# Layer 3 of a four-layer kernel: routing six of eight experts by rows, with two computed for every token

## What was changed

Experts 0 and 1 are computed for all tokens as before. For the other six, each token's one or two choices are counted: VectorE ranks the logits, TensorE multiplies the 0/1 choices by a triangular and an all-ones matrix (`place_chosen`, between the second and the third projection), and VectorE makes a row number for each choice, each expert's rows starting at a multiple of 128. GpSimd scatters the normalised rows to DRAM by indirect DMA (8 of them), reads 13 tiles of 128 rows back, and reads for each tile the weights of the expert that owns it (512 KB, a ring of 5). TensorE transposes the tiles and runs up and down products of 128 rows; the results go to DRAM, 8 indirect DMAs gather them per token, and VectorE mixes them by weight. Rows for choices of experts 0 and 1 fall into spare tiles, cleared in the first layers. The choosing now stands ahead of the rotations on VectorE, the two dense experts ahead of the scores, the gate ahead of head 12.

```diff
+CHOICES = 2
+DENSE = 2
+ROUTED = E - DENSE
+TILES = (CHOICES * S + ROUTED * (P - 1)) // P
+SPARE = NT * DENSE
...
# layers_0_and_1, SyncE: the DRAM rows cleared
+                sp.dma_start(kept.by_tile(kept.routed_dram)[:, 0:TILES, :], beside[:, 0:P].unsqueeze(1).to_broadcast([P, TILES, P])).then_inc(cleared, 16)
+                sp.dma_start(kept.by_tile(kept.expert_dram)[:, TILES:, :], beside[:, 0:P].unsqueeze(1).to_broadcast([P, SPARE, P])).then_inc(cleared, 16)
...
# layer2, loads for layer 3: 2 MB of up weights become 1 MB of two experts
-        weights3 = [(kept.wup[:, e, :], w["L3_upT"][:, e, :]) for e in range(E)] + [(kept.rw[:, :], w["L3_ffn_router_w"]),
+        weights3 = [(kept.rw[:, :], w["L3_ffn_router_w"]),
+                    (kept.above[:, :], w["L3_above"]), (kept.every[:, :], w["L3_every"]),
+                    (kept.dense[:, :, :], w["L3_experts"][0:DENSE * P, :].rearrange("(e p) f -> p e f", p=P)),
...
# layer3, the plan
-        moe = [("up", e, c) for e in range(2) for c in range(FC)] + [("down", 0, t) for t in range(NT)]
-        for e in range(2, E):
-            moe += [("up", e, c) for c in range(FC)] + [("down", e - 1, t) for t in range(NT)]
-        first, last_of = 4 * FC, len(moe) - 2 * FC - 1
+        moe = [("turn", 0), ("up", 0)]
+        for j in range(1, TILES):
+            if j % NT == NT - 1 and j // NT + 1 < BATCHES:
+                moe.append(("turn", j // NT + 1))
+            moe.append(("up", j))
+            moe.append(("down", j - 1))
+        moe.append(("down", TILES - 1))
+        before_low = len(moe) - 5
+        for n in range(ITEMS):
+            plan.append(("score", n))
+            plan += moe[before_low * n // ITEMS:before_low * (n + 1) // ITEMS]
+        plan += [("turn_low", 0)] + moe[before_low:]
...
# SyncE
-                sp.dma_start(wdown[:, :, :], w["L3_downT"]).then_inc(down_loaded, 16)
+                for b in range(BATCHES - 2):
+                    sp.wait_ge(*made_kept.at(b + 1))
+                    send_made(b)
...
# GpSimd
+                def read_experts(j):
+                    if j >= RING:
+                        pool.wait_ge(*down_ready.at(j - RING + 1))
+                    at = bass.IndirectOffsetOnAxis(ap=expert_row[:, j:j + 1], axis=0)
+                    pool.indirect_dma_start(out=experts[:, j % RING, :], out_offset=None, in_=w["L3_experts"], in_offset=at).then_inc(experts_read[j % RING].sem, 16)
+                pool.wait_ge(*slots_made.at(1))
+                for n in range(CHOICES * NT):
+                    at = bass.IndirectOffsetOnAxis(ap=slot[:, n:n + 1], axis=0)
+                    pool.indirect_dma_start(out=kept.routed_dram, out_offset=at, in_=xn[:, n % NT, :], in_offset=None).then_inc(scattered, 16)
+                pool.wait_ge(*expert_rows_made.at(1))
+                for j in range(RING - 2):
+                    read_experts(j)
+                pool.wait_ge(scattered, 16 * CHOICES * NT)
+                for b in range(BATCHES):
+                    tiles = slice(tiles_of(b).start, tiles_of(b).stop)
+                    pool.dma_start(routed[:, tiles, :], kept.by_tile(kept.routed_dram)[:, tiles, :]).then_inc(routed_read[b], 16)
+                for j in range(RING - 2, TILES):
+                    read_experts(j)
+                pool.wait_ge(made_sent, 16 * BATCHES)
+                for n in range(CHOICES * NT):
+                    at = bass.IndirectOffsetOnAxis(ap=slot[:, n:n + 1], axis=0)
+                    pool.indirect_dma_start(out=got[:, n, :], out_offset=None, in_=kept.expert_dram, in_offset=at).then_inc(gathered, 16)
...
# VectorE
+                choose()
+                place_rows()
+                place_experts()
                 dve.wait_ge(tables_loaded, 16 * len(tables))
                 rotate(0)
                 dve.wait_ge(loaded, 16 * len(weights))
...
                 rotate(1)
...
+                weigh()
+                for e in range(DENSE):
+                    add_dense(e)
...
-                add_expert(E - 1)
+                keep_last_made()
+                mix_choices()
                 gate_out()
...
# ScalarE
-                    if h == SIDE:
+                    if h == 3 * SIDE:
                         gate()
...
# TensorE
+                pe.wait_ge(kept.layer3_read, 16 * kept.layer3_loads)
+                for t in range(NT):
+                    last = pe.matmul(pY[:, 0, t * E:(t + 1) * E], xnT[:, t * P:(t + 1) * P], rw[:, :], start=True, stop=True)
+                last.then_inc(lg_ready.sem, 1)
                 for n, bank in enumerate((0, 1, 3, 2)):
+                    if n == 2:
+                        place_chosen()
...
+                    for c in range(FC):
+                        last = pe.matmul(up_bank(j)[:, c * P:(c + 1) * P], wup(j, c), routedT[:, j, :], start=True, stop=True)
...
+                for n in range(DENSE * FC):
+                    dense_up(n)
+                for e in range(DENSE):
+                    dense_down(e)
...
-                for t in range(NT):
-                    down(E - 1, t)
                 scores_by_key(2)
```

More of the change, by code:

```diff
@@ L2117, in _ @@
                 pool.wait_ge(*vz_cleared.at(1))
-                for slot in range(2):
-                    pool.memset(v_columns(slot, 2 * HD + slot, 1), 1.0).then_inc(pool_set, 1)
+                for side in range(2):
+                    pool.memset(v_columns(side, 2 * HD + side, 1), 1.0).then_inc(pool_set, 1)
                 pool.wait_ge(pool_set, 6)
+                def read_experts(j):
[12 more added lines that the diff above has]
+                for b in range(BATCHES):
+                    tiles = slice(tiles_of(b).start, tiles_of(b).stop)
+                    pool.dma_start(routed[:, tiles, :], kept.by_tile(kept.routed_dram)[:, tiles, :]).then_inc(routed_read[b], 16)
[5 more added lines that the diff above has]
+                    pool.indirect_dma_start(out=got[:, n, :], out_offset=None, in_=kept.expert_dram, in_offset=at).then_inc(gathered, 16)
             @block.vector
@@ L2148, in rotate, with choose @@
                     dve.wait_ge(*(q_full, k_full)[one].at(1))
+                def choose():
+                    dve.wait_ge(kept.layer3_read, 16 * kept.layer3_loads)
+                    dve.wait_ge(*lg_ready.at(1))
+                    dve.tensor_tensor(lg_sum[:, :, :], pY[:, 0, 0:NT * E].rearrange("p (t e) -> p t e", t=NT), rb[:, :].unsqueeze(1).to_broadcast([P, NT, E]), ALU.add).then_inc(lg_kept.sem, 1)
+                    dve.wait_ge(*lg_kept.at(1))
+                    other = lg_sum[:, :, :].unsqueeze(2).to_broadcast([P, NT, E, E])
+                    own = lg_sum[:, :, :].unsqueeze(3).to_broadcast([P, NT, E, E])
+                    dve.tensor_tensor(more[:, :, :, :], other, own, ALU.is_gt)
+                    link.then(dve.tensor_tensor(same[:, :, :, :], other, own, ALU.is_equal))
+                    link.then(dve.tensor_tensor(same[:, :, :, :], same[:, :, :, :], earlier[:, :, :].unsqueeze(1).to_broadcast([P, NT, E, E]), ALU.mult))
+                    link.then(dve.tensor_tensor(more[:, :, :, :], more[:, :, :, :], same[:, :, :, :], ALU.add))
+                    link.then(dve.tensor_reduce(rank[:, :, :], more[:, :, :, :], AX.X, ALU.add))
+                    dve.wait_ge(*none_chosen.at(1))
+                    dve.tensor_scalar(chosen[:, 0:NT, :], rank[:, :, :], CHOICES - 0.5, None, ALU.is_lt).then_inc(chosen_made.sem, 1)
+                    for n in range(CHOICES):
+                        last = dve.tensor_scalar(is_choice[:, n, :, :], rank[:, :, :], float(n), None, ALU.is_equal)
+                    link.then(last)
+                    dve.tensor_reduce(ltop[:, :], lg_sum[:, :, :], AX.X, ALU.max, negate=True).then_inc(lg_top.sem, 1)
@@ L2173, in route @@
-                    link.then(last)
-                    for t in range(NT):
[L2175 to L2187, removed]
+                    link.then(dve.tensor_tensor(of_choice[:, :, :, :], is_choice[:, :, :, :], pr[:, :, :].unsqueeze(1).to_broadcast([P, CHOICES, NT, E]), ALU.mult))
+                    link.then(dve.tensor_reduce(share[:, :], of_choice[:, :, :, :].rearrange("p c t e -> p (c t) e"), AX.X, ALU.add))
@@ L2188, in add_expert, with add_dense @@
+                    link.then(dve.scalar_tensor_tensor(comb[:, :, :], rank[:, :, :], CHOICES - 0.5, pr[:, :, :], ALU.is_lt, ALU.mult))
+                def add_dense(e):
+                    dve.wait_ge(*dense_ready.at(e + 1))
+                    if e:
+                        dve.wait_ge(*dense_added.at(e))
+                    for t in range(NT):
+                        part, of_token = dense_down_bank(e)[:, t * D:(t + 1) * D], comb[:, t, e:e + 1]
                         if e == 0:
-                            last = dve.tensor_scalar(acc[:, t, :], part, share, None, ALU.mult)
+                            last = dve.tensor_scalar(acc[:, t, :], part, of_token, None, ALU.mult)
@@ L2190, in add_expert, with keep_last_made @@
                         else:
```

(116 more changed lines are left out.)

138 lines of the change are left out of this document (94 added, 44 removed).

## What the kernel has to compute

```python
def _L3_ffn_ref(x, router_w, router_b, expert_up, expert_down):
    ...
    logits = x_flat @ router_w + router_b
    probs = jax.nn.softmax(logits, axis=-1)
    top_w, top_idx = jax.lax.top_k(probs, TOP_K)          # TOP_K = 2
    comb = jnp.sum(top_w[..., None] * jax.nn.one_hot(top_idx, E, dtype=x.dtype), axis=1)
    for e in range(E):                                    # E = 8, dff = 512
        h = jax.nn.gelu(x_flat @ expert_up[e].T, approximate=False)
        out_e = h @ expert_down[e].T
        output = output + comb[:, e:e + 1] * out_e
# layer 3
xn = _layernorm(x, axis=-1)
s = _L3_attn_ref(xn, ...)     # 16 heads of 8, rotary, causal
g = _silu(_L3_ffn_ref(xn, ...))
x = x + s * g
```

## The kernel as it stood

| | us |
|---|---|
| Executions timed | 486.63, 524.04, 482.26; median 486.63 |
| Profiled execution, span of the slowest core (no time of its own is listed beside it) | 477.4 |
| Spans of all cores | 471.8 to 477.4 |
| PE busy / DVE / ACT / POOL | 416.6 / 321.1 / 263.7 / 75.0 |

### One profiled run, no edit

One profiled execution on the slowest core, in us unless ns is written; L12 is line 12 of the kernel. 1 busy time (PEld: TensorE's weight loads), 2 busy tenths in 40 slices (PEclk: granted clock), 3 DMA queues, 4 the chain that ended last, 5 costly groups with the idle time before them and its releaser, 6 DMA issues. The chain is left out here.

```text
span 477.4 us, 8553 instructions; the slowest of 8 cores (471.8 to 477.4 us)
## 1 busy us (share of the span) xinstructions
PE 416.6 (87%) x2933; PEld 298.8 (63%) x2958; DVE 321.1 (67%) x806; ACT 263.7 (55%) x663; POOL 75.0 (16%) x146
## 2 busy tenths in 40 slices
PE   3899999999999978998766778888969999999984
PEld 2376657766769647997544656666744567777543
DVE  1579898999884655588594879897344667672117
ACT  3356757766666375666242777888622532225770
POOL 2113343244213102131261000000000000000000
PEclk9999999999999999899899788999977999999999
DMA  5976000000000073000158999999578660000000
GB/s 118 262 177 177 23 22 3 22 24 1 23 23 22 25 198 112 0 1 1 23 158 196 274 242 275 278 280 254 136 225 288 162 89 1 1 1 6 1 0 23
DMA packets 66905, 49.54 MB, mean 104 GB/s; under 512 B 7271, under 2 KB 62619, under 8 KB 66715
## 3 DMA queue, kind: packets, MB, share of 16 engines
q1 hardware_dynamic: 65294, 46.62, 36.8%
q0 software_dynamic: 704, 1.59, 1.5%
q10 hardware_dynamic: 864, 0.79, 0.6%
HBM read 30.81 MB, written 18.09 MB: 102 GB/s over the span
## 5 line engine op out<-in xcount | busy, mean ns | idle before, releaser
L1766 ACT ACTIVATE c_prob<-c_pS,c_low 128x128 f32<-128x128 f32 (+1 forms) x64 | 34.9, 546 | 16.1 <-DVE c_low L1670 16.1
L2277 ACT ACTIVATE d_hid<-d_pX 128x512 f32<-128x512 f32 x32 | 18.9, 599 | 43.8 <-PE d_pX L2347 43.8
L1880 PE MATMUL c_pT<-c_ident,c_prob 128*128 128x128 f32 x160 | 31.3, 297 | 7.9 <-ACT c_probT L1773 4.0
L2347 PE MATMUL d_pX<-d_xnT,wup 128*128 128x512 f32 x64 | 31.7, 608 | 1.0 <-ACT d_hid L2277 1.0
L2358 PE MATMUL d_pX<-d_wdown,d_hid 128*128 128x128 f32 x224 | 29.6, 279 | 0.0
L1026 PE MATMUL a_pG<-a_projected,a_wg 128*128 128x512 f32 x48 | 26.4, 633 | 3.2 <-DVE a_act_in L532 3.1
L2358 PEld LDWEIGHTS d_pX<-d_wdown,d_hid 128*128 128x128 f32 x224 | 27.0, 192 | 1.9 <-issue 1.0
L2296 ACT ACTIVATE d_probT<-d_pX 128x512 f32<-128x512 f32 (+1 forms) x48 | 20.9, 565 | 8.4 <-PE d_pX L2391 5.0
L757 ACT ACTIVATE a_prob<-a_pS,a_low 128x128 f32<-128x128 f32 (+3 forms) x32 | 16.9, 527 | 15.4 <-DVE a_low L544 15.4
L1033 PE MATMUL a_pU<-a_projected,a_wu 128*128 128x512 f32 x48 | 25.1, 604 | 0.1
L2200 DVE TENSOR_REDUCE d_low<-d_pY 128x1 f32<-128x256 f32 (+3 forms) x42 | 19.6, 486 | 7.6 <-PE d_pY L2335 7.5
(11 more groups left out here) (452 smaller groups left out, 1118.9 us busy)
## 6 DMA issues: line engine op xcount, KB each, us to landing
band_dram<-c_prob SPq DMA_DIRECT2D x32, 192.0 KB, 4.3
c_rel<-rel_dram SPq DMA_DIRECT2D x26, 192.0 KB, 4.8
rel_dram<-c_by_place SPq DMA_DIRECT2D x16, 256.0 KB, 4.7
c_band<-band_dram SPq DMA_DIRECT2D x16, 256.0 KB, 4.8
x_all<-x SPq DMA_DIRECT2D x8, 256.0 KB, 5.7
rel_dram<-a_beside SPq DMA_DIRECT2D x8, 256.0 KB, 4.0
ln_rows<-a_ln SPq DMA_DIRECT2D x8, 256.0 KB, 2.3
wup<-L_upT SPq DMA_DIRECT2D x8, 256.0 KB, 6.6
```

The source lines that it names most:

```text
L1766: act.activation(prob[:, h % 3, at_prob(n):at_prob(n) + k_of(n)], pS[:, n % SB, 0:k_of(n)], ACT.Exp, bias=low[:, n:n + 1], scale=-1.0, acc ...
L1880: last = pe.transpose(pT[:, bank_of["item", n], u * P:(u + 1) * P], prob[:, n // NT % 3, at_prob(n) + u * P:at_prob(n) + (u + 1) * P], ide ...
L2277: act.activation(hid[:, e % 2, c, :], up_bank(n), ACT.Gelu).then_inc(hid_made.sem, 1)
L2347: pe.matmul(up_bank(n), wup[:, e, c * P:(c + 1) * P], xnT[:, :], start=True, stop=True).then_inc(up_ready.sem, 1)
```

## On the chip

New time over old: 1.0131, so slower.

The kernel with the change takes 495.56 us (median of 4 runs, 487.93 to 503.89); beside it the kernel before takes 484.44 us (4 runs, 482.21 to 524.04). The ratio is 1.0131, with an interval of 1.0066 to 1.0195: slower by 1.3%. The profiled execution took 494.01 us; its slowest core, core 0, has a span of 492.2 us, where the slowest before had 477.4 us. The spans of the eight cores go from 472.5 to 492.2 us (before: 471.8 to 477.4).

What follows compares the result with a forecast made beforehand. Layer 3 was taken as bound by TensorE, busy 9.95 of 10 us. Gains of 3.4 + 2.5 + 3.0 = 8.9 us, less 1.5 us for a lower clock and VectorE, gave 479 us, range 468 to 494.

Steps and rivals of the forecast that it cites:

- so scores would start near 389.5: Layer 3, first score: 383.5 before, with key terms issued at 372.8; an estimated 6 us of choosing and placing delays it.
- where 4 were forecast: Ahead of the first score: the two dense experts, 14 us, end earlier, so TensorE idles some 4 us.
- The choosing ahead of the rotations: Some twenty small VectorE operations and one trip to TensorE ahead of both rotations make query and key rows 6 us later.
- The stretch from the first score to the transposition of the row extremes: Score window: about 25 product pieces instead of 35, 45.4 us becoming some 36; the turn starts 3.4 us earlier.
- The distance from that transposition to the exponentials: Behind the turn of the lows: five product pieces instead of eight and a half end some 2.5 us sooner.
- ScalarE's idle time behind the last down product: Between exponentials: the last expert's down product left ScalarE 3.03 us idle; this goes, a gain of 3.0 us.
- The strongest slower way that the forecast named: Serial GpSimd transfers, first turn holding TensorE's queue 10 us, gathers holding ScalarE's gate 6 us: 495 us; slower by over 2%: 0.22.
- the other terms: Gains of 3.4 us to the turn, 2.5 behind it, 3.0 between exponentials; 1.5 given back for lower clock and VectorE.

## Afterwards

### Why the prediction was wrong

The kernel was forecast at 479 us, 468 to 494, and took 495.56 us: just outside the range and on the other side, 1.3% slower by the ratio, where 479 us is 1.6% under the 486.63 us then known of the kernel before. The main cause is that the way of the key terms through DRAM, on which the first score waits, took a median of 22.6 us (16.0 to 26.4 by core) and not 10.7 to 11.4 as before, because the bytes of the expert rows moved at the same time. The step of the forecast that failed is "so scores would start near 389.5": it moved the key terms by the 6 us of the choosing and took the rest of their way, 10.7 us from issue to first score, as it was. On the slowest core the first score ran at 403.9 us. While the terms go to DRAM and back, GpSimd asks for rows and for the weights of five tiles on another queue, over the same 16 DMA engines: 3.69 MB on core 0, some 15.4 us at the 240 GB/s moved there. TensorE stands 7.9 to 15.9 us ahead of the first score, where 4 were forecast. With only 16 of 128 weight rows read for each tile, the way took 14.7 to 17.9 us on cores 0 to 3, where it had taken 21.4 to 26.4. With the weights already loaded, in a kernel whose mixed rows came by plain loads, the ratio fell from 1.0047 to 0.9865. Both kernels leave out part of the work (they compute with other weights than the tokens chose, and the second mixes rows of fixed places), so they show what the bytes cost and are not themselves a faster kernel.

The Trainium skill, "DMA: Bandwidth & Descriptors", section "Queues, rings and completion order", says that each DMA engine takes turns between the queues that have work for it, a packet at a time, and that a semaphore step lands only after the earlier writes of that engine across its queues. This trace agrees in direction: the load of key terms on which the first score waits landed 14.2 us after its issue with the other queue busy, where it took 4.3 us before.

Point by point:

- The choosing ahead of the rotations, forecast at 6 us: core 0 issued its key terms 5.7 us later. It held.
- The stretch from the first score to the transposition of the row extremes, forecast to shrink from 45.4 to 36 us: 36.3 to 39.9 us by core, 37.6 on core 0. It held within two microseconds on most cores. A tile's two products took 0.95 us each, where 0.86 and 0.89 were taken, and the first ones ran at half the clock (0.52 granted from 400 to 410 us, the 1.2 GHz level, behind 15.9 us of an idle TensorE; 1.00 from 410 on).
- The distance from that transposition to the exponentials, forecast 2.5 us less: 8.5 us became 5.8, 2.7 less. It held.
- ScalarE's idle time behind the last down product, forecast to go and to give 3 us: it went on the four cores of one die, where the first exponential to the end takes 36.8 to 37.6 us instead of 40.0 to 40.7. On the other four a new stop of 6.9 to 8.0 us between exponentials took its place, and they take 43.5 to 44.9 us. There the signal of TensorE for which ScalarE waited reached its semaphore 5.9 to 7.0 us behind the start of TensorE's own record, while GpSimd issued eight indirect gathers; on the first four it took 0.3 us. With the eight as plain loads of SyncE all eight cores took 36.9 to 37.6 us, and the ratio to the kernel before was 1.0047 where the change as it was has 1.0131. The intervals of these two ratios, each beside its own runs of the kernel before, overlap; the lengths on the eight cores are the stronger sign.

The strongest slower way that the forecast named has nearly the right time, 495 us, but by luck: the mechanism is another. It had TensorE's queue held 10 us by the first transposition of routed rows, behind the first score; the hold stands ahead of the first score and is made of bytes on other queues. It had the gathers hold the gate on ScalarE for 6 us; with the gate moved behind all exponentials the kernel took 497.98 us (490.29 us before on that chip) and the stop stayed behind the eighteenth exponential. That the gathers cost ScalarE time was right (6.9 to 8.0 us on one die); it waits for TensorE's signal and not at the gate.

On the slowest core the lengths close: 5.7 later, 14.6 more of round trip, 7.8 and 2.7 less, 4.9 more at the end, together 14.7 of the 14.8 us of span. With plain loads of the mixed rows and the expert weights loaded ahead the kernel took 477.97 us, 0.9865 of the kernel before, and the forecast of 479 us is 0.984 of the 486.63 us beside which it was made; so the other terms were sized about right. The order in which the bytes go is no way out: with the expert rows asked for only after the key terms were back, the first score came 13.6 us behind the issue on core 0, but the first expert tile stood 7.9 us, the stretch of the scores took 45.3 to 46.9 us again on the four cores read, and the time was 493.68 us (490.29 us before on that chip).

Left open: the 4 us of round trip that stay when most of the expert rows are gone; whether the engine, the queue or the kind of address of the gathers makes the late signals; and why these are on one die alone in an execution, and not always the same.

### What to carry to other kernels

A short trip through DRAM that everything waits for must be priced with the bytes that other queues ask for in the same microseconds: add them up over the trip and divide by the rate that the windows show. Where weights become data-dependent, their loads move from a time that can be set freely to the moment at which the choice is known; ask what else uses the DMA engines just then. Changing the order of such loads only moves the wait if both sides are wanted at the same time: load what does not depend on the choice earlier, or make the bytes fewer.

### What the runs showed of the hardware that was not expected

While GpSimd issued indirect DMAs back to back (0.95 us each, 1.26 us apart), semaphore steps of TensorE came late on the four cores of one die: the one that ScalarE waited for 5.9 to 7.0 us behind the start of TensorE's record (455.94 to 461.88 on core 0), and 0.3 us behind on the four cores of the other die with the same instructions. In five profiled executions with these gathers one die shows the stop; with plain loads of SyncE in their place, in two, the steps were 0.3 us behind on all cores. The views of the profile name the releaser "remote" or "another core or an unknown queue"; only the semaphore's own steps beside TensorE's records show who was late.
